# A transformer layer on one core: the latents' projection as six rounded products, with the key-only rows made in it

**Profile.** One profiled execution on the slowest core, in us unless ns is written; L12 is line 12 of the kernel. 1 busy time (PEld: TensorE's weight loads), 2 busy tenths in 40 slices (PEclk: granted clock), 3 DMA queues, 4 the chain that ended last, 5 costly groups with the idle time before them and its releaser, 6 DMA issues.

```text
span 993.2 us, 14387 instructions
## 1 busy us (share of the span) xinstructions
PE 910.0 (92%) x5060; PEld 587.1 (59%) x5060; DVE 680.0 (68%) x1299; ACT 538.4 (54%) x969; POOL 605.9 (61%) x552
## 2 busy tenths in 40 slices
PE   6768788999999999999999999999999999998897
PEld 4334344575666666675656666665756666665576
DVE  4566567777767777778677676777777776764354
ACT  3226455656556565756566564756565564546442
POOL 2005344858677585848587584848486775859460
PEclk8567889999999999999999999999999999999999
DMA  4431130304131311304031312213041312110100
GB/s 119 110 104 41 33 85 20 97 8 114 25 92 40 94 45 50 89 19 115 14 107 26 98 41 60 79 31 108 8 114 25 92 40 77 41 43 1 43 17 27
DMA packets 51383, 59.45 MB, mean 60 GB/s; under 512 B 9872, under 2 KB 36816, under 8 KB 51248
## 3 DMA queue, kind: packets, MB, share of 16 engines
q1 hardware_dynamic: 49168, 57.23, 21.4%
q10 hardware_dynamic: 2144, 1.31, 0.7%
HBM read 21.28 MB, written 8.91 MB: 30 GB/s over the span
## 4 chain that ended last, share of the span: by engine, by line
PE 78%; DVE 11%; ACT 4%; SPq 2%; issue 2%; POOL 1%; DMA 1%; POOLq 0%
PE bU L961 11%; PE bMX L995 11%; PE bST L976 11%; PE bGF L1069 7%; PE bGF L1070 5%; PE bGF L1057 5%; PE bGF L1078 5%; PE bGF L1079 4%; PE bL L950 3%; DVE shift L759 3%; PE bL L952 3%; PE bGA L1028 3%; SPq L366 2%; DVE yl L843 2%; PE bGF L1063 2%
## 5 line engine op out<-in xcount | busy, mean ns | idle before, releaser
L575 ACT ACTIVATE E<-bST 128x512 f32<-128x512 f32 x512 | 294.8, 595 | 243.9 <-PE bST L976 241.8
L759 DVE TENSOR_REDUCE shift<-bMX 128x1 fp32r<-128x512 f32 x512 | 338.1, 684 | 109.2 <-PE bMX L995 106.5
L494 POOL TENSOR_TENSOR esum<-E 128x512 f32<-128x512 f32 x128 | 163.1, 1300 | 157.7 <-ACT E L575 157.7
L995 PE MATMUL bMX<-KS,CQX 98*128 98x512 f32 x512 | 230.7, 457 | 19.9 <-DMA KS<-gscr 9.6
L976 PE MATMUL bST<-CQS,KS 106*128 106x512 f32 x512 | 221.4, 437 | 4.1 <-ACT E L575 3.6
L494 POOL TENSOR_TENSOR esum<-esum,E 128x512 f32<-128x512 f32 x128 | 165.2, 1308 | 25.1 <-ACT E L575 25.1
L470 POOL TENSOR_TENSOR hl<-hid,hh 128x512 fp32r<-128x512 f32 x116 | 152.9, 1334 | 34.2 <-DVE hh L846 34.2
L976 PEld LDWEIGHTS bST<-CQS,KS 106*128 106x128 f32 x512 | 97.9, 192 | 80.0 <-issue 54.7
L995 PEld LDWEIGHTS bMX<-KS,CQX 98*128 98x128 f32 x512 | 102.1, 200 | 63.6 <-DVE shift L759 35.6
L846 DVE CAST hh<-hid 128x512 fp32r<-128x512 f32 x128 | 88.7, 693 | 67.1 <-ACT hid L677 67.1
L961 PE MATMUL bU<-E,V 128*32 128x512 f32 x1024 | 127.8, 618 | 0.0
(11 more groups left out here) (172 smaller groups left out, 1150.5 us busy)
## 6 DMA issues: line engine op xcount, KB each, us to landing
KS<-gst SPq DMA_DIRECT2D x366, 64.0 KB
xln<-in_L_attn_h_t SPq DMA_DIRECT2D x16, 512.0 KB, 5.0
x<-in_L_attn_h_t SPq DMA_DIRECT2D x16, 512.0 KB, 4.0
out<-ob SPq DMA_DIRECT2D x64, 128.0 KB, 1.8
CQS<-CQX SPq DMA_DIRECT2D x16, 192.0 KB, 2.5
KS<-gst ACTq DMA_DIRECT2D x18, 64.0 KB
E<-in_L_attn_W_O SPq DMA_DIRECT2D x1, 1024.0 KB
hid<-in_L_ffn_W SPq DMA_DIRECT2D x1, 1024.0 KB, 6.4
```

What stands on the lines that cost most here:

```text
L494: g.tensor_tensor(esum[:, j, :], first, E[:, kt, j, :], ALU.add).then_inc(es_done, 1)
L575: a.activation(E[:, kt, j, :], ST[n % 2][:, :], ACT.Exp, scale=SCALE).then_inc(e_done, 1)
L759: v.reduce_max(shift[p][:, t, KM + head:KM + head + 1], MX[m % 2][:, :], AX.X).then_inc(mx_done, 1)
L995: mm(MX[m % 2][:, :], CQX[p][:, t * P:(t + 1) * P], KS[p][0:KM, head, :], start=True, stop=True).then_inc(mx_full, 1)
```

**Timings so far.**

| what | value |
|---|---|
| median of 3 runs | 990.38 us (989.98 to 991.28) |
| the profiled execution | 994.99 us, span 993.2 us |
| TensorE (PE) busy | 910.0 us, 92% |
| VectorE (DVE) busy | 680.0 us, 68% |
| GpSimd (POOL) busy | 605.9 us, 61% |
| ScalarE (ACT) busy | 538.4 us, 54% |
| the chain that ended last, by engine | PE 78%, DVE 11%, ACT 4% |
| three stretches of 57 us from 457 us on | PE busy 55.14, 55.15 and 55.13 us; granted clock 1.00, 0.97 and 1.00 |
| 0 to 57 us and 57 to 114 us | PE busy 37.24 and 44.30 us; granted clock 0.70 and 0.67 |

**Reference program.**

```python
# x: (16, 512, 256) f32; 8 heads, D_K = 128, D_C = 32, D_HR = 32
h   = layernorm(x)
c_q, c_kv, k_r = h @ W_DQ + b_DQ, h @ W_DKV + b_DKV, h @ W_KR + b_KR   # each (16, 512, 32)
q   = concat(heads(c_q @ W_UQ + b_UQ), heads(c_q @ W_QR + b_QR))
k   = concat(heads(c_kv @ W_UK + b_UK), k_r for every head)
att = softmax(q @ k.T / sqrt(160)) @ heads(c_kv @ W_UV + b_UV)
x   = x + att @ W_O + b_O
y   = layernorm(x)
x   = x + relu(y @ tern(W1).T + b1) @ tern(W2).T + b2   # tern: weights rounded to -1, 0, 1
```

**Change tried.** The 8 key-only rows are computed in K, from weights folded once at the start: `wk` gets the 8 columns `W_DKV, W_KR @ AF` in place of the second copy of W_DQ (the other 24 are zero), so GB is gone. K's operands are split: the weights into `wkh` and `wkl`, the input into `yh` and `yl`, buffers which the feed-forward part already has. K is then six float32r products, three for each half of the 256 inputs. X0 and X1 end with a subtraction on VectorE; ScalarE writes the two copies of c_q in two instructions, and `grow` after them.

```diff
 
-TASKS_A = {0: "G1", 5: "V", 9: "X0", 11: "X1", 13: "K", 15: "GB", 18: "G0", 29: "R"}
...
 V_AT = {"G1": (0, 0), "LT1": (0, 0), "rec1": (1, 0), "back1": (1, 0), "un1": (3, 0), "H4": (3, 1),
-        "ln stats a": (3, 1), "ln stats b": (3, 1), "H5": (4, 0), "H6": (6, 0), "O0": (11, 0), "H7": (11, 1),
-        "O1": (12, 1), "K": (14, 1), "ln2 stats": (15, 0), "Y0": (16, 0), "LT0": (16, 1), "GB": (16, 1),
-        "rec0": (17, 0), "back0": (17, 0), "Y1": (18, 0), "Y2": (18, 1), "G0": (19, 0), "Y3": (20, 1), "un0": (21, 0),
-        "T0": (21, 1), "T1": (23, 1), "H0": (23, 1), "H1": (25, 1), "H2": (31, 0), "H3": (31, 1)}
+        "ln stats a": (3, 1), "ln stats b": (3, 1), "H5": (4, 0), "H6": (6, 0), "X0": (10, 0), "O0": (11, 0),
+        "H7": (11, 1), "X1": (12, 0), "O1": (12, 1), "K": (14, 1), "ln2 stats": (15, 0), "Y0": (16, 0),
+        "LT0": (16, 1), "rec0": (17, 0), "back0": (17, 0), "Y1": (18, 0), "Y2": (18, 1), "G0": (19, 0), "Y3": (20, 1),
+        "un0": (21, 0), "T0": (21, 1), "T1": (23, 1), "H0": (23, 1), "H1": (25, 1), "H2": (31, 0), "H3": (31, 1)}
 
 S_AT = {"ln a": 6, "ln b": 7, "ln2 a": 16, "ln2 b": 19}
...
         neghalf = sb("neghalf", [P, NT])
         negone = sb("negone", [P, NT])
         epsc = sb("epsc", [P, NT])
-        wk = sb("wk", [P, KD, P])
+
+        wkh = sb("wkh", [P, KD, P], F32R)
+        wkl = sb("wkl", [P, KD, P], F32R)
         bkc = sb("bkc", [P, 1])
         bG = sb("bG", [P, NG])
-        gb = sb("gb", [H, 1])
 
...
         tb = [bank[j][:, H * DC:H * DC + H] for j in range(2)]
         tr_qr = bank[2][0:DR, 0:H * DC]
         prod = bank[3][0:DC, 0:H * (DC + 1)].rearrange("p (h c) -> p h c", h=H)
+        wk = un[:, 0, 0:KD * P].rearrange("p (k c) -> p k c", k=KD)
+        wkT = Ef[W:2 * W, 7712:7968].rearrange("p (k d) -> p k d", k=KD)
         tv = L[:, 0:H * DC].rearrange("p (h c) -> p h c", h=H)
         tbv = L[:, H * DC:H * DC + H]
...
                     for i in range(KD):
                         at(w2n[i], W2[i * P:(i + 1) * P, :])
                 if st.a:
-                    made, read = a_index(st, "GB") + 1, (s + 1) * N_KS * 16
+                    made, read = a_index(st, "K") + 1, (s + 1) * N_KS * 16
                     sp.wait_ge(ga_free, made)
                     wait(sp, ks_in[1], read)
-                    sp.dma_start(gscr[st.par].rearrange("a h s -> h a s"), grow[:, :, :].bitcast(F32)).then_inc(g_sent, 16)
+                    sp.dma_start(gscr[st.par].rearrange("a h s -> h a s"), grow[DC:DC + H, :, :].bitcast(F32)).then_inc(g_sent, 16)
                 if st.ffn:
                     send(st, 0)
...
             g.memset(neghalf[:, :], -0.5).then_inc(o_sent[0], 16)
             g.memset(ones32[:, :], 1.0).then_inc(o_sent[1], 16)
+            g.memset(wk[:, :, DC:2 * DC], 0.0).then_inc(wz_done, 1)
             g.memset(negmagic, -MAGIC).then_inc(o_sent[2], 16)
...
                 def at(dst, src):
                     with nc.allow_non_contiguous_dma(reason="short bias columns, once"):
                         act.dma_start(dst, src).then_inc(w_k, 16)
-                for j, (w, b) in enumerate(((W_DQ, b_DQ), (W_DQ, b_DQ), (W_DKV, b_DKV), (W_KR, b_KR))):
+                for j, w, b in ((0, W_DQ, b_DQ), (2, W_DKV, b_DKV), (3, W_KR, b_KR)):
                     at(wk[:, :, j * DC:(j + 1) * DC], w.rearrange("(k p) c -> p k c", p=P))
                     at(bkc[j * DC:(j + 1) * DC, :], b.rearrange("(c a) -> c a", a=1))
...
                 s = st.s
                 act.wait_ge(ga_full, n + 1)
                 if task[0] == "X":
-                    a.activation(xT[:, int(task[1]), :], GA[:, :], ACT.Copy).then_inc(ga_free, 1)
+                    a.activation(yh[:, int(task[1]), :], GA[:, :], ACT.Copy).then_inc(xh_done, 1)
                 elif task == "K":
                     a.activation(T2[W:2 * W, :], GA[W:2 * W, :], ACT.Identity, bias=bkc[W:2 * W, 0:1])
                     if st.sm:
                         wait(act, cqs_in, (s + 1) * 16)
-                    a.activation(CQX[st.par][0:2 * DC, :], GA[0:2 * DC, :], ACT.Identity,
-                                 bias=bkc[0:2 * DC, 0:1]).then_inc(kh_done, 1)
+                    for copy in range(2):
+                        a.activation(CQX[st.par][copy * DC:(copy + 1) * DC, :], GA[0:DC, :], ACT.Identity,
+                                     bias=bkc[0:DC, 0:1])
+                    wait(act, g_sent, (s + 2) * 16)
+                    a.activation(grow[DC:DC + H, 0, :], GA[DC:DC + H, :], ACT.Identity,
+                                 bias=bkc[DC:DC + H, 0:1]).then_inc(kh_done, 1)
                 elif task == "V":
                     wait(act, pv_full, s * NG * NT)
...
                     wait(act, st_full, s * SLOTS)
                     a.activation(CQS[1 - st.par][3 * DC:KS_ROWS, :], GA[3 * DC:KS_ROWS, :],
                                  ACT.Copy).then_inc(ga_free, 1)
-                elif task == "GB":
-                    wait(act, g_sent, (s + 2) * 16)
-                    a.activation(grow[:, 0, :], GA[0:H, :], ACT.Identity, bias=gb[:, 0:1]).then_inc(gh_done, 1)
                 else:
                     gr = int(task[1])
...
                 v.tensor_copy(LQ[:, :, DC], tb[0]).then_inc(lq_done, 1)
                 dve.wait_ge(rk_done, 1)
                 v.tensor_tensor(bqk, tb[0], bkT, ALU.mult).then_inc(bqk_done, 1)
+
+            def latent_weights():
                 dve.wait_ge(prod_full, 1)
-                v.tensor_copy(bG[:, :], U[:, 0:NG])
-                v.tensor_copy(gb[:, :], L[0:H, 0:1]).then_inc(bg_done, 1)
+                v.tensor_copy(bG[:, :], U[:, 0:NG]).then_inc(bg_done, 1)
+                dve.wait_ge(wk_turned, 1)
+                v.tensor_copy(wkT, GF[W:2 * W, 0:KD * P].rearrange("p (k d) -> p k d", k=KD)).then_inc(wkT_done, 1)
+                dve.wait_ge(wg_full, 1)
+                v.tensor_copy(bkc[DC:DC + H, :], L[DC:DC + H, 0:1])
+                v.tensor_copy(wk[:, :, DC:DC + H], MX[0][:, 0:KD * H].rearrange("p (k h) -> p k h", k=KD)).then_inc(wg_done, 1)
+                dve.wait_ge(wg_done, 1)
+                v.tensor_copy(wkh[:, :, :], wk).then_inc(wg_done, 1)
+                dve.wait_ge(wg_done, 2)
+                v.tensor_tensor(wkl[:, :, :], wk, wkh[:, :, :], ALU.subtract).then_inc(wg_done, 1)
                 dve.wait_ge(af_done, 1)
                 dve.wait_ge(w_qr, 16 * N_QR)
                 for half in range(2):
...
 
             def dve_a_task(st, task, n):
                 s = st.s
-                if task == "K":
+                if task[0] == "X":
+                    k = int(task[1])
+                    dve.wait_ge(xh_done, (s + 2) * KD + k + 1)
+                    v.tensor_tensor(yl[:, k, :], GA[:, :], yh[:, k, :], ALU.subtract).then_inc(ga_free, 1)
+                elif task == "K":
                     dve.wait_ge(kh_done, s + 3)
                     v.scalar_tensor_tensor(T2[0:W, :], GA[W:2 * W, :], bkc[W:2 * W, 0:1], T2[W:2 * W, :].bitcast(F32),
                                            ALU.add, ALU.subtract)
                     v.scalar_tensor_tensor(CQX[st.par][2 * DC:3 * DC, :], GA[0:DC, :], bkc[0:DC, 0:1],
-                                           CQX[st.par][0:DC, :].bitcast(F32), ALU.add,
+                                           CQX[st.par][0:DC, :].bitcast(F32), ALU.add, ALU.subtract)
+                    v.scalar_tensor_tensor(grow[DC:DC + H, 1, :], GA[DC:DC + H, :], bkc[DC:DC + H, 0:1],
+                                           grow[DC:DC + H, 0, :].bitcast(F32), ALU.add,
                                            ALU.subtract).then_inc(ga_free, 1)
-                elif task == "GB":
-                    dve.wait_ge(gh_done, (s + 2) * 3 + 1)
-                    v.scalar_tensor_tensor(grow[:, 1, :], GA[0:H, :], gb[:, 0:1], grow[:, 0, :].bitcast(F32),
-                                           ALU.add, ALU.subtract).then_inc(ga_free, 1)
                 else:
                     gr = int(task[1])
-                    dve.wait_ge(gh_done, (s + 1) * 3 + 3 if gr else (s + 2) * 3 + 2)
+                    dve.wait_ge(gh_done, (s + 1) * 2 + 2 if gr else (s + 2) * 2 + 1)
                     v.scalar_tensor_tensor(gst[:, 1, :], GA[:, :], bG[:, gr:gr + 1], gst[:, 0, :].bitcast(F32),
                                            ALU.add, ALU.subtract).then_inc(ga_free, 1)
...
                     mm(prod[:, h, :], RK[:, h, :], LQ[:, h, :], start=True, stop=True)
                 for h in range(H):
                     r = (h % G) * DC
-                    mm(U[r:r + DC, h // G:h // G + 1], LQ[:, h, 0:DC], bkT[:, h:h + 1], start=True, stop=True)
+                    last = mm(U[r:r + DC, h // G:h // G + 1], LQ[:, h, 0:DC], bkT[:, h:h + 1], start=True, stop=True)
+                last.then_inc(prod_full, 1)
+                pe.wait_ge(w_k, 16 * N_K)
+                pe.wait_ge(wz_done, 1)
+                for k in range(KD):
+                    last = tr(GF[:, k * P:(k + 1) * P], wk[:, k, :], ident[:, :])
```

(35 more changed lines are left out.)

**Outcome.** Slower: a run takes 1.2% more time than it did.

The changed kernel takes 1003.98 us, the median of four runs (1000.06 to 1008.32), against 990.83 us before; the ratio is 1.0119 with a 95% interval of 1.0087 to 1.0150. Forecast were 981 us and a range of 973 to 989.

What follows compares the result with a forecast made beforehand. The prediction took TensorE to bound the kernel in the steady steps. It gained 18 us over 16 batches, less 7 for the X1 wait, 1 for exponentials and maxima and 1 at the start, giving 981 us, range 973 to 989.

Steps and rivals of the forecast that it cites:

- the X1 wait: Ahead of K in steady batches: K waits for VectorE's X1 subtraction behind the cast, up to 0.9 us, taken as 0.45.
- K, six products of 0.23 for four of 0.43: K on TensorE: six float32r matmuls cost 1.38 us against 1.72 for four float32 instructions, 0.34 us less a batch.
- GB and its wait: TensorE in each batch: GB's two products go, 0.46 us, and its wait for K's VectorE part, 0.33 us.
- exponentials and maxima behind K: After K, behind one more ScalarE copy and two VectorE subtractions: they have slack, so 1 us in all.
- together: Whole kernel: 18 us gained over 16 batches, less 7, 1 and 1, leaves 9 us.
- the start, once: At the start: folded weights ahead of K and ScalarE and VectorE instructions before G0, while GB goes: about 1 us more.
- TensorE bounds the steps: Steady steps: TensorE is busy over 55 of 57 us, so its time saved is time gained unless a new wait comes.
- I take half of them: Ahead of K: half of the up to 0.9 us X1 waits counted, 0.45 us a batch, 7 us.
- They have slack: Exponentials and maxima behind K: they come later but have slack, so the delay costs 1 us in all.
- The rival named for the slower side: X1 wait in every batch (14 us), late exponential (8), start (1): 995 us; slower by over 0.2% given 0.08.

**Why the prediction was wrong.**

The main cause of the slower kernel: TensorE waits in every step, just ahead of K (the projection to the latents), for VectorE's new subtraction of the second half of the input, X1, which was put behind a cast of 1.79 us. That moves K back by 0.81 us a step. With that subtraction put ahead of the cast, and nothing else changed, the kernel fell from 1.0125 to 0.9991 of the time before (993.33 beside 993.36 us), and the step from 55.4 to 54.4 us. The second cause is a late exponential and VectorE work behind K, 0.68 and 0.22 us a step. The third comes once, from the start: with K unsplit in the first two batches alone the ratio was 1.0057, 7 us less, of which the steady steps had 1.7 at most.

Measured against the forecast the order is another. It was off by 1.05 us a steady step: 0.84 in the exponentials and VectorE work behind K, which it had put at almost nothing, and 0.36 in the X1 wait, which it had put at half; K and the key-only product (GB) together gave back 0.15 more than forecast. The start adds 4 to 6 us once.

Point by point, in us for a steady step:

| step of the prediction | forecast | measured |
|---|---|---|
| K, six products of 0.23 for four of 0.43 | -0.34 | -0.21; 1.41 us when no wait comes ahead, so -0.31 |
| GB and its wait | -0.79 | -1.07 |
| wait for the subtraction of X1 | +0.45 | +0.81 |
| exponentials and maxima behind K | +0.06 (1 us in all) | +0.68 and +0.22 |
| together | -0.6 | +0.4 |
| the start, once | +1 | +5 to +7 |

- That TensorE bounds the steps was right, and so were the prices of its instructions: 0.23 us for a float32r product and 0.43 for each of the float32 instructions. The Trainium skill, FP8 and Floating Point Precision, section TensorE Precision Notes, has a true float32 product as four passes through the array. The traces agree within a tenth: two instructions of 0.43 us make one product, 3.7 times the 0.23 of a float32r one, so four such passes in K's half against three split products is a gain of a fifth, not more.
- The X1 wait was foreseen with its cause, and mis-sized: the step that failed was "I take half of them". The half has no ground in the trace of the kernel before, where the cast is long (1.75 to 1.80 us) in eleven of the twelve steps from 200 to 860 us and short (0.54) in one. In the changed kernel all eight steps from 400 to 850 us show the same 0.7 us of wait, and the first matmul behind it costs 0.1 us more (six of eight in the kernel with the unsplit start; in the other two the cast took 0.57 us). The cast's length hangs on GpSimd: each of these long casts ended 0.28 or 0.29 us behind a GpSimd instruction, and so did the cast in all twelve steps once it stood behind the subtraction, where it took 1.20 to 1.22 us. The Trainium skill has the reason: VectorE: DVE Perf Modes, section The perf-mode tier table, lets a float32 copy within SBUF use both read ports, and GPSIMD Engine Reference, section Specifications, has the SBUF interfaces shared with VectorE, with contention for such instructions. The trace agrees: the cast takes 0.39 us at its shortest and 1.81 at its longest, while the subtraction, which reads PSUM, takes 0.68 beside GpSimd's work and 0.68 to 0.69 without it.
- "They have slack", said of the exponentials and maxima behind K, was the step that failed in kind, and the largest miss. The forecast counted one ScalarE copy more in a row. There are two more: two instructions stood between K's result and the exponential of slot 14 before, four after, as the copy of the key-only rows, which used to come later, joined them. That put the exponential 1.51 us later after K's first ScalarE instruction (2.79 us for 1.28), while GB's removal brought the score product of slot 16, which needs it, 1.07 us nearer. The slack was smaller than the two together. With the copy of the key-only rows moved behind the exponential of slot 15, and the subtraction ahead of the cast, the wait was gone, the step took 53.79 us instead of 54.41 with the subtraction moved alone, and the ratio was 0.9940 (0.9909 to 0.9972), near the 0.991 that was forecast (981 of 990 us). The 0.22 us arises at a feed-forward product (667.14 us), whose weight load was released by VectorE's addition to a row block of the output; no run isolates it.
- The start was under-counted, 1 us for 5 to 7. The longer line of instructions was seen, but it costs more: 1.5 to 2.7 us of it by the second load of keys (70.86 and 72.05 in two profiles with the split, 69.33 without). What was not foreseen is a lower clock beside it. From 50 to 100 us the granted clock, which is either half or full, is 0.58 on average with the split, 0.64 without it there, and 0.69 before; from 0 to 200 us it is 0.77, 0.78 and 0.80. How the 5 to 7 us divide between the line and the clock isn't settled.
- The rival named for the slower side had the right form, a full X1 wait and a late exponential, at 995 us; it had the start at 1 us. A slower kernel was given a chance of 0.08 and should have had more: eleven long casts of twelve stood in the trace before.

**What to carry to other kernels.**

When a full engine gets less work, its next instructions come nearer to what they wait for; so check each wait behind the saved work, for every consumer, with the saving taken off its start and every instruction that now stands ahead of its producer counted. A new instruction on a side engine is priced by its place in that engine's order: ahead of a long neighbour instead of behind it, the same subtraction was worth 13 us. When a duration varies from step to step, count in how many steps it is long before pricing it by a share, and forecast both ends: here a half was assumed, and eleven steps of twelve were long.

**What the runs showed of the hardware that was not expected.**

- Small waits may cost through the clock. With 1.06 us of wait ahead of the sums and 0.66 ahead of K in each step (K's ScalarE instructions moved behind the exponential of slot 14), the granted clock fell to 0.50 for some 3 us in ten steps in a row, 1.6 us a step (58.06 against 56.48). The row of falls ended in the one step that had no wait ahead of K, and a later step had both waits and no fall. In the kernels with one of the two waits, or neither, a fall came in none to three of the steady steps.
- The same kernel's mean granted clock differs between executions, 0.950 to 0.959 in 13 of the kernel before, and the time with it: 996.64 us at 0.950, 988.08 at 0.957. In the one trace of that kernel the clock averages 0.80 in the first 200 us and is near 1.00 later, so most of its time at half clock lies in the start; whether the differences between executions do too, no run shows.
- A VectorE cast of 128x512 that took 0.42 to 0.43 us with GpSimd idle took from 0.39 to 1.81 beside its instructions, and every one of the long ones ended 0.28 or 0.29 us after a GpSimd instruction. In the one step of the kernel before in which this cast was short (0.54 us), it was GpSimd's pair of additions that took longer, 2.69 us instead of 2.50.
